# A graph layer's opening on one core: weights' products ahead of the list's counts on TensorE

**Profiler page.** One profiled execution on the slowest core, in us unless ns is written; L12 is line 12 of the kernel. 1 busy time (PEld: TensorE's weight loads), 2 busy tenths in 40 slices (PEclk: granted clock), 3 DMA queues, 4 the chain that ended last, 5 costly groups with the idle time before them and its releaser, 6 DMA issues.

```text
span 314.4 us, 5515 instructions
## 1 busy us (share of the span) xinstructions
PE 287.8 (92%) x2124; PEld 225.9 (72%) x2124; DVE 231.1 (74%) x477; ACT 142.1 (45%) x250; POOL 14.6 (5%) x33
## 2 busy tenths in 40 slices
PE   0889988999999899999998999999996999999993
PEld 0868756777778465578686888888884788878882
DVE  4899999988889689827841599998777435436775
ACT  0554333323333451332222449896585268553432
POOL 6072000000000000001000000000000000000000
PEclk9999999999999999999999999999999799999999
DMA  7960003395567956399948800000000450001222
GB/s 214 373 209 24 0 0 60 41 124 87 105 116 127 125 135 133 69 141 149 92 101 192 320 2 0 1 0 3 0 0 0 146 190 0 2 0 67 70 101 92
DMA packets 43945, 28.37 MB, mean 90 GB/s; under 512 B 34644, under 2 KB 36079, under 8 KB 43919
## 3 DMA queue, kind: packets, MB, share of 16 engines
q1 hardware_dynamic: 42095, 26.45, 39.4%
q10 hardware_dynamic: 1344, 1.18, 1.3%
q0 software_dynamic: 480, 0.39, 0.6%
HBM read 19.20 MB, written 8.81 MB: 89 GB/s over the span
## 4 chain that ended last, share of the span: by engine, by line
PE 60%; DVE 26%; ACT 5%; DMA 4%; issue 4%; SPq 0%; DVEq 0%; ACTq 0%
PE bank L769 11%; PE bank L844 9%; PE bank L867 8%; PE bank L704 6%; PE bank L602 5%; PE bank L619 4%; DVE hot_space L1266 3%; DVE hot_space L1262 2%; PE bank L803 2%; DVE x_t_lo L1192 2%; DVE xn L1155 2%; DMA adj_space<-adjacency 2%; DVE stats L1149 2%; PE bank L691 2%; DMA adjacency<-stage 2%
## 5 line engine op out<-in xcount | busy, mean ns | idle before, releaser
L878 ACT COPY stage<-bank 125x500 f32<-125x500 f32 x25 | 14.4, 576 | 56.1 <-PE bank L602 56.1
L602 PEld LDWEIGHTS bank<-hot_space 128*128 128x128 bf16 x750 | 21.2, 96 | 13.2 <-issue 13.1
L602 PE MATMUL bank<-hot_space 128*128 128x50 bf16 x750 | 23.0, 183 | 4.6 <-DVE hot_space L1266 4.6
L769 PE MATMUL bank<-sup_hi,a_hi 128*128 128x512 f32 x60 | 23.9, 398 | 0.0
L769 PE MATMUL bank<-sup_hi,a_lo 128*128 128x512 f32 x60 | 23.4, 391 | 0.0
L769 PE MATMUL bank<-sup_lo,a_hi 128*128 128x512 f32 x60 | 23.4, 390 | 0.0
L1266 DVE TENSOR_TENSOR hot_space<-hot_space,wgt_b 128x1500 bf16<-128x1500 bf16 x25 | 23.3, 934 | 0.0
L1262 DVE TENSOR_TENSOR hot_space<-key_h,iota_h 128x1280 bf16<-128x1280 f16 x25 | 20.5, 819 | 0.0
L704 PE MATMUL bank<-xn,x_space 128*128 128x512 f32 x40 | 18.8, 605 | 0.1
L691 PE MATMUL bank<-sup_hi,rows_hi 128*128 128x512 f32 x40 | 16.3, 408 | 1.2 <-DVE rows_lo L1374 1.2
L1561 DVE TENSOR_TENSOR hid_lo<-hid,hid_hi 128x512 fp32r<-128x512 f32 (+1 forms) x12 | 7.2, 603 | 13.8 <-ACT hid_hi L1093 13.7
(11 more groups left out here) (264 smaller groups left out, 699.5 us busy)
## 6 DMA issues: line engine op xcount, KB each, us to landing
adj_space<-adjacency SPq DMA_DIRECT2D x9, 625.0 KB, 7.4
adjacency<-stage SPq DMA_DIRECT2D x25, 218.8 KB
x_sb<-in_x SPq DMA_DIRECT2D x10, 256.0 KB, 8.4
out_y<-x_a SPq DMA_DIRECT2D x7, 256.0 KB
w_in_t<-in_w_in_turned ACTq DMA_DIRECT2D x1, 1024.0 KB, 8.3
adj_space<-in_L_gnn_weight SPq DMA_DIRECT2D x4, 256.0 KB, 8.0
adj_space<-in_L_mix_W_out SPq DMA_DIRECT2D x1, 1024.0 KB, 8.4
w_in_sb<-in_L_mix_W_in SPq DMA_DIRECT2D x1, 1024.0 KB, 7.0
```

Of the source, the lines that this page charges most:

```text
L602: last = mm(pt(("adj", g))[:, SPAN * i:SPAN * (i + 1)], hot_row[:, g % RING, i], hot_col[:, g % RING, k, i], start=(k == 0), stop=(k == 2))
L769: mm(pt(("out", m))[:], a[:, k, :], sup[:, k, :], start=(k == 0 and i == 0), stop=False)
L878: cp(out_ap, in_ap).then_inc(drained[turn[use][0]], 1)
```

**Old kernel.**

| what | before |
| --- | --- |
| median of 3 runs | 318.75 us (318.56 to 318.9) |
| profiled execution's own time | 316.09 us |
| its span | 314.4 us |
| TensorE (PE) busy | 287.8 us (92%) |
| VectorE (DVE) busy | 231.1 us (74%) |
| ScalarE (ACT) busy | 142.1 us (45%) |
| granted TensorE clock, mean | 0.994 |
| chain that ended last | PE 60%, DVE 26%, ACT 5%, DMA 4%, issue 4% |

**Task.**

```python
edge_index = jnp.stack([src, dst])             # 21250 edges, sorted by dst, 1250 nodes
xn = layernorm(x)                              # x: 1250 x 512
support = xn @ gnn_weight                      # 512 x 512
gnn = segment_sum(support[src] * edge_weight[:, None], dst) + gnn_bias
x_mid = (xn @ W_in + b_in)                     # 8 heads of 64
q, k, v = x_mid @ Wq, x_mid @ Wk, x_mid @ Wv   # per head; softmax of q over slices, of k over nodes
x = x + gnn + (q @ (k.T @ v)) @ W_out + b_out
x = x + two_best_experts(layernorm(x))
```

**Patch.** TensorE does the weights' products (`w_qk`) and the bias row before the counts. ScalarE does a root on a constant first, then the casts of the graph weight and of the products, then the first tile's root. VectorE makes the digit masks before it waits for the list, takes the products' remainders around the first tile's normalisation, and spreads the graph weight's remainders. The first projection of the first tile waits for its operands part by part; the second tile's transposes move from before it to behind the first tile's second projection, and the third tile's root moves into the loop.

```diff
 @block.tensor
+            pe.wait_ge(S("two_in"), 32)
+            pe.wait_ge(S("w_in_t_in"), 16)
+            for m in range(C):
...
+                end(last, ("w_qk", m))
+            pe.wait_ge(S("b_in_in"), 16)
...
+            end(last, "b_qk_row")
             pe.wait_ge(S("list_hot"), 1)
             for c in range(EC):
...
             end(last, "start")
-            pe.wait_ge(S("two_in"), 32)
-            pe.wait_ge(S("w_in_t_in"), 16)
-            for m in range(C):
...
-            end(last, "b_qk_row")
             wait_drained(pe, "b_qk_row")
...
+            def first_ready(i, c):
+                if i == 0:
+                    pe.wait_ge(S("w_gnn_hi"), c + 1)
+                elif i == 2:
+                    pe.wait_ge(S("w_gnn_lo"), c + 1)
+                elif c == 0:
+                    wait_drained(pe, ("x_t", 0))
             for t in range(T):
                 if t == 2:
                     turn_edges()
                 adj_signal(slot_groups(3 * t))
-                wait_drained(pe, ("x_t", t))
                 wait_free(pe, ("support", t))
                 if t == 0:
-                    pe.wait_ge(S("w_gnn_lo"), C)
-                if t + 1 < T:
-                    turn_x(t + 1)
-                project(("support", t), t, w_gnn_hi, w_gnn_lo, True)
+                    pe.wait_ge(S("x_t_hi"), 1)
+                    project(("support", t), t, w_gnn_hi, w_gnn_lo, True, first_ready)
+                else:
+                    wait_drained(pe, ("x_t", t))
+                    if t + 1 < T:
+                        turn_x(t + 1)
+                    project(("support", t), t, w_gnn_hi, w_gnn_lo, True)
...
                 project(("qk", t), t, w_qk_hi, w_qk_lo, False)
+                if t == 0:
+                    turn_x(1)
 @block.scalar
             act.wait_ge(S("eps"), 1)
-            root(0)
+            nc.scalar.activation(early_root[:], eps[:], ACT.Sqrt, bias=eps[:]).then_inc(S("early_root"), 1)
             for c in range(C):
                 act.wait_ge(S(f"w_gnn_in{c}"), 16)
                 cp(w_gnn_hi[:, c, :], w_gnn[:, c, :]).then_inc(S("w_gnn_hi"), 1)
-            round_x(0)
-            root(1)
             for m in range(C):
                 wait_filled(act, ("w_qk", m))
                 cp(w_qk_hi[:, m, :], pt(("w_qk", m))[:]).then_inc(S("w_qk_hi"), 1)
-            root(2)
+            root(0)
             drain("b_qk_row", b_qk_row[:], pt("b_qk_row")[0:1, :])
+            round_x(0)
+            root(1)
             wait_filled(act, "b_qk")
             cp(b_parts[:], pt("b_qk")[:]).then_inc(S("b_round"), 1)
...
                 if t == 0:
-                    for k in range(3, T):
+                    for k in range(2, T):
                         root(k)
 @block.vector
             v.memset(eps[:], EPS).then_inc(S("eps"), 1)
+            v.wait_ge(S("iota_i"), 2)
+            link(nc.vector.tensor_copy(iota_h[:], iota_i[:, 0:P]))
+            link(nc.vector.tensor_copy(part_f[:], part_i[:]))
...
+            link(ts(low_mask[:], iota_h[:, 0:LOW], low_f[:], None, ALU.is_equal))
             v.wait_ge(S("dst_in"), 16)
...
-            v.wait_ge(S("iota_i"), 2)
-            link(nc.vector.tensor_copy(iota_h[:], iota_i[:, 0:P]))
...
             measure(0)
-            link(nc.vector.tensor_copy(part_f[:], part_i[:]))
...
-            link(ts(low_mask[:], iota_h[:, 0:LOW], low_f[:], None, ALU.is_equal))
+            rest_w_qk(0)
             normalise(0)
+            for m in range(1, C):
+                rest_w_qk(m)
             wait_filled(v, "count")
             nc.vector.tensor_copy(count_sb[:], pt("count")[0:BH, 0:LW]).then_inc(drained[0], 1)
             rest_gnn(0)
-            measure(1)
-
+            rest_x(0)
+            rest_gnn(1)
             wait_filled(v, "start")
...
             ts(start_u[0:GR, :], start_f[0:GR, :, 1], float(NE - WE), None, ALU.min).then_inc(S("starts"), 1)
-            for c in range(1, C):
-                rest_gnn(c)
...
-            rest_x(0)
-            normalise(1)
-            measure(2)
-            for m in range(C):
-                v.wait_ge(S("w_qk_hi"), m + 1)
...
+            rest_gnn(2)
+            rest_gnn(3)
+            measure(1)
             v.wait_ge(S("b_round"), 1)
             tt(b_parts[32:64, :], pt("b_qk")[32:64, :], b_parts[32:64, :].bitcast(F32), ALU.subtract
                ).then_inc(drained[turn["b_qk"][0]], 1)
+            normalise(1)
+            measure(2)
```

More of the change, by code:

```diff
@@ L143, in build @@
         eps = sb("eps", [P, 1])
+        early_root = sb("early_root", [P, 1])
         q_buf = sb("q_buf", [P, 4, D // 2])
@@ L529, in end @@
                 ins.then_inc(filled[turn[use][0]], 1)
+            pe.wait_ge(S("two_in"), 32)
+            pe.wait_ge(S("w_in_t_in"), 16)
+            for m in range(C):
+                view = pt(("w_qk", m))[:].rearrange("p (k n) -> p k n", k=2)
+                for p in range(C):
+                    last = mm(view[:, :, 2 * SL * p:2 * SL * (p + 1)], w_in_t[:, p, P * m:P * m + P],
+                              two_qk[:].rearrange("p k h s -> p k (h s)"), start=True, stop=True)
+                end(last, ("w_qk", m))
+            pe.wait_ge(S("b_in_in"), 16)
+            view = pt("b_qk_row")[:].rearrange("p (k n) -> p k n", k=2)
+            for p in range(C):
+                last = mm(view[0:1, :, 2 * SL * p:2 * SL * (p + 1)], b_in_col[:, p:p + 1],
+                          two_qk[:].rearrange("p k h s -> p k (h s)"), start=True, stop=True)
+            end(last, "b_qk_row")
             pe.wait_ge(S("list_hot"), 1)
@@ L612, in turn_q, with project @@
                 end(last, ("q_t", t))
-            def project(use, t, w_hi, w_lo, first):
+            def project(use, t, w_hi, w_lo, first, parts_ready=None):
                 pairs = [(x_t_hi[:, t % 2], w_hi), (x_t_lo[t % 2], w_hi), (x_t_hi[:, t % 2], w_lo)]
@@ L618, in project @@
                     for c in range(C):
+                        if parts_ready:
+                            parts_ready(i, c)
                         last = mm(pt(use)[:], x_part[:, c, :], w_part[:, c, :], start=(first and i == c == 0),
@@ L1125, in _ @@
             as_pairs = lambda flat: flat.rearrange("p (n two) -> p n two", two=2)
+            v.wait_ge(S("iota_i"), 2)
+            link(nc.vector.tensor_copy(iota_h[:], iota_i[:, 0:P]))
+            link(nc.vector.tensor_copy(part_f[:], part_i[:]))
+            ts(low_i[:, 0:1], part_i[:], float(BY_LOW), None, ALU.mult)
+            link(ts(block_f[:, 0:1], part_f[:], 0.0, None, ALU.add))
+            ts(block_f[:, 1:2], part_f[:], float(GR), None, ALU.add)
+            link(ts(low_i[:, 1:2], low_i[:, 0:1], 16, None, ALU.logical_shift_right))
+            ts(base_f[:], block_f[:], float(KR), None, ALU.mult)
+            link(nc.vector.scalar_tensor_tensor(out=low_f[:], in0=low_i[:, 1:2], scalar=float(-LOW), in1=part_f[:],
+                                                op0=ALU.mult, op1=ALU.add))
+            link(ts(low_mask[:], iota_h[:, 0:LOW], low_f[:], None, ALU.is_equal))
             v.wait_ge(S("dst_in"), 16)
@@ L1131, in _ @@
             nc.vector.tensor_copy(hi_h[:], hi_i[:].unsqueeze(2).to_broadcast([EP, EC, 2]))
-            nc.vector.scalar_tensor_tensor(out=lo_h[:], in0=hi_i[:].unsqueeze(2).to_broadcast([EP, EC, 2]),
-                                           scalar=float(-LOW), in1=lo_i[:].unsqueeze(2).to_broadcast([EP, EC, 2]),
-                                           op0=ALU.mult, op1=ALU.add)
-            v.wait_ge(S("iota_i"), 2)
-            link(nc.vector.tensor_copy(iota_h[:], iota_i[:, 0:P]))
+            link(nc.vector.scalar_tensor_tensor(out=lo_h[:], in0=hi_i[:].unsqueeze(2).to_broadcast([EP, EC, 2]),
+                                                scalar=float(-LOW), in1=lo_i[:].unsqueeze(2).to_broadcast([EP, EC, 2]),
+                                                op0=ALU.mult, op1=ALU.add))
             tt(hot_hi[:].rearrange("p e (n two) -> p e n two", two=2),
@@ L1161, in rest_gnn, with rest_x, rest_w_qk @@
                    ).then_inc(S("w_gnn_lo"), 1)
-            measure(0)
-            link(nc.vector.tensor_copy(part_f[:], part_i[:]))
[L1165 to L1171, removed]
-            link(ts(low_mask[:], iota_h[:, 0:LOW], low_f[:], None, ALU.is_equal))
+            def rest_x(t):
+                v.wait_ge(S("x_t_hi"), t + 1)
+                tt(x_t_lo[t % 2].rearrange("p c n -> p (c n)"), pt(("x_t", t))[:],
+                   x_t_hi[:, t % 2].rearrange("p c n -> p (c n)").bitcast(F32), ALU.subtract
+                   ).then_inc(drained[turn[("x_t", t)][0]], 1)
+            def rest_w_qk(m):
+                v.wait_ge(S("w_qk_hi"), m + 1)
+                tt(w_qk_lo[:, m, :], pt(("w_qk", m))[:], w_qk_hi[:, m, :].bitcast(F32), ALU.subtract
+                   ).then_inc(drained[turn[("w_qk", m)][0]], 1)
+            measure(0)
+            rest_w_qk(0)
             normalise(0)
+            for m in range(1, C):
+                rest_w_qk(m)
```

(12 more changed lines are left out.)

**Estimate beforehand.** The prediction took VectorE's chain of waits from 23.05 to 52.28 us as the bound; the second tile's remainder, starting 8.3 us late, adds to 318.75 to give 327.0 us, range 322.5 to 329.5.

**Outcome.** Slower: a run takes 2.8% more time than it did.

| what | before | after |
| --- | --- | --- |
| median of 4 runs | 318.65 us (316.99 to 318.9) | 327.13 us (325.77 to 328.48) |
| ratio, 95% interval | | 1.0277 (1.022 to 1.0335) |
| profiled execution, its span | 316.09, 314.4 us | 328.48, 326.7 us |
| PE, DVE, ACT busy | 287.8, 231.1, 142.1 us | 296.5, 232.8, 142.7 us |
| granted TensorE clock, mean | 0.994 | 0.978 |

The change costs 8.5 us by the medians; the interval allows 7.0 to 10.7 us (0.022 and 0.0335 of 318.65). The two profiled executions lie 12.3 us apart in span: before's took 316.09 us, less than all four timed runs, and after's 328.48, the longest of its four.

What follows compares the result with a forecast made beforehand.

Steps and rivals of the forecast that it cites:

- VectorE bounds this stretch: From 23.05 us, the second tile's rounding remainder, to 52.28 us the chain of waits runs on VectorE almost without a break.
- its lateness reaches the end: Whatever delays VectorE's remainder of the second tile should reach the kernel's end; that remainder starts 8.3 us late.
- counter-case: Slack in the next forty microseconds absorbs VectorE's early lateness, TensorE's projections set the pace: about 319 us; within 0.2% 0.04.
- the masks and the root made ahead save nothing: Early mask work (about 1.1 us) and the hidden table load (1.28 us) lie where VectorE now waits.
- the last gate: Second tile's transposes follow the first tile's second projection; with rounding they end at 31.4 us, and the remainder starts then.
- The term that was mis-sized: TensorE's weights' products, 3.84 us before, start at about 10.5 us and end with the bias row near 15.4.
- the forecast's 19.8: TensorE's counts, now behind the products and bias row, end near 19.8 us instead of 13.2.
- the remainder's delay: VectorE's remainder of the second tile starts at 31.4 us instead of 23.05, 8.3 us late.
- the same sum: Time before plus the remainder's delay: 318.75 + 8.3 = 327 us.
- 3.4 in the forecast: The first tile's first projection on TensorE begins at 22.4 us and takes 3.4 us, to 25.8.

**Why the prediction was right, and where a term was not.**

The main cause of the 8.5 us: VectorE works in one fixed order, and behind its remainder of the second tile the chain of waits runs on it almost alone for 30 us (23 to 53 us before, 33 to 63 in the changed kernel). The change makes that remainder start at 33.12 us instead of 23.05, with seven measurements and all later tiles behind it. Nothing takes that up: at the keys' product with `xn`, close behind the loop over the tiles, the lateness is still 123.80 - 113.64 = 10.16 us, inside the interval of the loss, 7.0 to 10.7 us.

- That VectorE bounds this stretch, and that its lateness reaches the end, was forecast and holds. The forecast's counter-case, lateness taken up in the next forty microseconds with a time near 319 us, did not happen.
- That the masks and the root made ahead save nothing, since they lie where VectorE now waits, fits the traces: its waits from 4 to 41 us sum to 12.1 us, against 1.0 in the kernel before, besides that one's wait for the list. No run takes the masks and that root alone.
- That the second tile's transposes behind the second projection would be the last gate holds. The kernel before with that move alone had the remainder 5.79 us late and a time 1.0274 (1.0195 to 1.0353) of its own; the changed kernel with the second tile's measurement, normalisation and transposes moved back up had it 3.6 us late and 1.0172 (1.0085 to 1.0258).
- The forecast did not see that moving the weights' products ahead of the counts is enough alone. The kernel before with only this move had the remainder 9.99 us late and took 1.0312 (1.0233 to 1.039): VectorE stood 9.09 us before the copy of the counts, which made that 8.90 us late, and a bias product and transposes at a granted clock of 0.50 added 1.1. And the changed kernel with only the counts put back first had the remainder at 33.12 again, up to 1.7 us of which may be the clock's doing (0.50 from 22 to 27 us there). These delays of the same instruction overlap, so undoing this one alone gave nothing.
- Nor did it see that the new order on VectorE and ScalarE is a third delay, of that copy. With the counts put back first they ended at 13.22 us, but VectorE copied them at 20.67 instead of 13.27, behind waits of 4.64 and 2.18 us for ScalarE. No run takes this part alone, and none undoes both moves on TensorE at once, so its share of the 10.07 us is open.
- The term that was mis-sized: the products were taken at their old 3.84 us and measured 6.32. They now come first on a TensorE that had done nothing, and the counts behind them end at 21.57 us, not at the forecast's 19.8. With TensorE kept busy from 2.59 us the products took 3.84 again, though the granted clock on record reads 1.00 in both. The Trainium skill states in "TensorE: Matmul & The Clock Gate", section "What's actually happening": "the default state is throttled, and activity releases the throttle". The trace agrees, with 6.32 against 3.84 us.
- So the remainder's delay was forecast as 8.3 us and is 10.07 in the trace. That the forecast time, 327.0, lies so near the measured 327.13 is luck: the same sum with 10.07 gives 328.8, and the interval, 7.0 to 10.7 us of loss, holds both delays.
- What the slow products cost by themselves is open. With them at 3.84 us the changed kernel still took 327.24 us, 1.0314 (1.024 to 1.0387) of the kernel before on its chip, because the first projection then ran at a granted clock of 0.50 and took 5.5 us (4.3 in the changed kernel, 3.0 in the kernel before, 3.4 in the forecast), so that the remainder came only 0.39 us earlier.

Open: the two profiled executions are 12.3 us apart, 2.1 more than the lateness at the keys' product with `xn`. In the changed kernel ScalarE waits 10.25 us, in two waits, for the last rows of the adjacency, and 8.71 in the kernel before; no run isolates that. Why the second tile moved up still leaves 3.6 us was read from waits only: in that kernel VectorE waits 4.0 us for the first tile's root and 1.7 for the products' casts, and not for the counts.

**What to carry to other kernels.**

When one engine's program order sets the pace, find the first instruction in it that a move on another engine will make late, and count its lateness as the price; work saved ahead of that point is worth nothing. Moves that delay the same instruction don't add up, so undo them one by one and all together before naming a cause. Price work that is moved to the start of a rested TensorE by a row from a rested TensorE, not by its old place.

**What was not expected of the hardware.**

TensorE's granted clock in the changed kernel, by stretches (busy PE, PEld, DVE, ACT, POOL, then the clock, DMA share, GB/s):

```profile
24.00:25.00 1.00, 1.00 (x5) 0.85 (x5) 0.90 (x6) 0.00 (x0) 0.00 (x0) 1.00 0.97 375
25.00:26.00 1.00, 1.00 (x5) 0.78 (x5) 1.00 (x3) 0.00 (x0) 0.81 (x1) 0.75 1.00 359
26.00:27.00 1.00, 1.00 (x4) 0.81 (x3) 0.84 (x3) 0.09 (x1) 0.69 (x2) 0.50 0.40 37
...
36.00:37.00 1.00, 1.00 (x4) 0.81 (x3) 0.96 (x4) 0.30 (x2) 0.00 (x0) 0.50 0.00 0
```

It fell to 0.50, the lower of the two levels (1.2 GHz), three times before 50 us, and in the kernel before not once before 98 us. The first fall came in the middle of the first projection, after 4.4 us of counts (170 products of 26 columns), the transposes and the starts, with no idle time on record longer than 0.8 us. The second and third followed idle times of 2.2 and 1.9 us. With TensorE kept busy from 2.59 us it fell too, at about 22 us, where no idle time since the products was longer than 0.3 us. A pass of four products took 1.91 us there instead of 1.09. In the changed kernel this cost little: the first projection ended at 28.26 us, before VectorE had the bias remainder that the second one waits for (28.39), and the lateness was 10.07 us at 33 us and 10.16 at 124. With the second tile moved up the same counts came first, and the clock stayed at 1.00 from 10 to 50 us; what sets off a fall after the counts is open.
